# Features of graph 1 with a third buffer and bank, and thirteen slots for the experts' rows

**Trace summary.** The page is one execution under the profiler, slowest core; times in us unless marked ns, Lnnn a source line. Parts: engine busy times, 40 slices in busy tenths (PEclk is TensorE's granted clock), DMA queues, the critical chain, the costliest instruction groups (busy, mean ns, idle before and its releaser), DMA issues.

```text
span 2409.2 us, 36897 instructions
## 1 busy us (share of the span) xinstructions
PE 1989.9 (83%) x9787; PEld 1255.0 (52%) x9787; DVE 1851.8 (77%) x5336; ACT 826.4 (34%) x2023; POOL 1604.6 (67%) x1778
## 2 busy tenths in 40 slices
PE   5766787768989889888876787999998999899926
PEld 3534444445555555555543565665655555555515
DVE  7588999889999999999977974665555555555567
ACT  3431111113333323333313653444433444343313
POOL 0476777777777777666774636777777777777710
PEclk9988999789999989999988878999999999999968
DMA  6354444444444444444463002233222332222259
GB/s 196 105 142 112 127 125 128 128 130 128 124 125 122 125 121 117 119 120 117 116 167 113 5 7 58 71 79 86 66 70 71 94 70 66 68 70 67 65 192 355
DMA packets 159142, 263.13 MB, mean 109 GB/s; under 512 B 41783, under 2 KB 81525, under 8 KB 158933
## 3 DMA queue, kind: packets, MB, share of 16 engines
q0 software_dynamic: 61376, 124.22, 22.3%
q1 hardware_dynamic: 97556, 136.47, 17.7%
HBM read 219.59 MB, written 40.98 MB: 108 GB/s over the span
## 4 chain that ended last, share of the span: by engine, by line
PE 28%; DVE 14%; issue 11%; POOL 7%; DMA 2%; DVEq 1%; ACT 0%; ACTq 0%; SPq 0%
PE pb L1289 10%; PE pb L1303 9%; DVE x_sb L2509 4%; PE pb L1391 2%; POOL tab L724 2%; PE pb L1276 2%; POOL dl L724 2%; POOL early L724 2%; DVE big L1684 1%; PE pb L1407 1%; DVE x_sb L1942 1%; DMA big<-Y 1%; DVE Gb L1720 1%; DVEq L2644 1%; DVE adt L1690 1%
## 5 line engine op out<-in xcount | busy, mean ns | idle before, releaser
L790 POOL DMA_INDIRECT Gb<-table,idx x560 | 570.5, 1019 | 233.0 <-issue 153.0
L1303 PE MATMUL pb<-Gb,early 128*128 128x256 f32 x1568 | 396.9, 397 | 48.9 <-DVE idx L2578 48.9
L1289 PE MATMUL pb<-big,Gb 128*128 128x512 f32 (+1 forms) x832 | 413.5, 612 | 10.4 <-DVE acc L1843 9.7
L1391 PE MATMUL pb<-Gb,Sall 128*128 128x264 f32 x1120 | 354.9, 419 | 38.8 <-DVE big L1684 37.5
L1303 PEld LDWEIGHTS pb<-Gb,early 128*128 128x128 f32 x1568 | 289.5, 194 | 137.0 <-DVE idx L2578 62.6
L2509 DVE TENSOR_SCALAR x_sb<-iota,x_sb 128x394 bf16<-128x394 f16 x1024 | 360.1, 397 | 0.0
L790 POOL DMA_INDIRECT early<-table,idx x272 | 278.1, 1022 | 100.3 <-issue 74.3
L1276 PE MATMUL pb<-x_sb 128*128 128x394 bf16 x1024 | 298.2, 334 | 43.2 <-DVE x_sb L2509 40.0
L724 POOL DMA_INDIRECT dl<-table,idx x224 | 220.5, 984 | 87.4 <-issue 64.6
L867 ACT ACTIVATE early<-pb,b1c 128x512 f32<-128x512 f32 (+1 forms) x208 | 137.6, 662 | 399.5 <-PE pb L1289 399.2
L857 ACT ACTIVATE x_sb<-pb 128x512 f16<-128x512 f32 x256 | 152.9, 597 | 350.7 <-PE pb L1268 350.7
(11 more groups left out here) (468 smaller groups left out, 3136.1 us busy)
## 6 DMA issues: line engine op xcount, KB each, us to landing
Sall<-dlT SPq DMA_DIRECT2D x186, 256.0 KB, 3.4
Y<-idx SPq DMA_DIRECT2D x96, 256.0 KB, 2.2
big<-Y SPq DMA_DIRECT2D x16, 1024.0 KB, 11.2
x_sb<-in_x_dram SPq DMA_DIRECT2D x8, 1536.0 KB, 16.7
Gb<-table,idx POOLq DMA_INDIRECT x560
early<-table,idx POOLq DMA_INDIRECT x480
out_dram<-x_sb SPq DMA_DIRECT2D x24, 256.0 KB
Gb<-in_L_ffn_W_dram SPq DMA_DIRECT2D x8, 512.0 KB, 6.3
```

The lines of the kernel that those rows point to most:

```text
L790: g.indirect_dma_start(out=G1[i % 3][:, k, :], out_offset=None, in_=g1.table, in_offset=bass.IndirectOffsetOnAxis(ap=g1.idx[:, c:c + 1], a ...
L1289: t = pe.matmul(pbank[b][:, 0:nt * 128], W1s[:, w, k, f * 128:f * 128 + 128], xT[:, t0:t0 + nt, k * 128:k * 128 + 128], start=k == 0, stop ...
L1303: t = pe.matmul(pbank[b][:, 0:D], hh[:, bi % 2, f, j * 128:j * 128 + 128], W2s[:, w, f, :], start=f == 0, stop=f == 3)
L1391: t = pe.matmul(sbank[m % 3][:, 0:g1.R], S1[:, i % 2, k, :], G1[(i - 2) % 3][:, k, :], start=first, stop=last)
```

**Timings so far.**

- median time (three executions): 2412.19 us (2410.57 to 2414.98)
- profiled execution, its own time: 2410.95 us
- its span in the profile: 2409.2 us
- TensorE busy: 1989.9 us (83%)
- VectorE busy: 1851.8 us (77%)
- ScalarE busy: 826.4 us (34%)
- GpSimd busy: 1604.6 us (67%)
- DMA, mean over the span: 109 GB/s

**Computes.**

```python
h = (x @ W).reshape(N, H, C)                       # graph 1: H = 8, C = 32, x normalized
a_src = jnp.einsum('nhc,hc->nh', h, att_src)
a_dst = jnp.einsum('nhc,hc->nh', h, att_dst)
alpha = jax.nn.leaky_relu(a_src[src] + a_dst[dst], negative_slope=NEG_SLOPE)
...
msg = h[src] * attn[:, :, None]
out = jax.ops.segment_sum(msg, dst, num_segments=N)
...
topk_s, topk_i = jax.lax.top_k(scores, TOP_K)      # scores: graph 2, TOP_K = 2
w = jax.nn.softmax(topk_s, axis=-1)
out = jnp.zeros_like(x)
for ei in range(NUM_EXPERTS):                      # 4 experts
    g = jnp.where(topk_i == ei, w, 0.0).sum(-1)
    hh = jax.nn.gelu(x @ W1[ei] + b1[ei], approximate=False)
    out = out + g[..., None] * (hh @ W2[ei] + b2[ei])
```

**Modification.** In the first stage the transposed tile has three buffers instead of two and its product three PSUM banks instead of two. TensorE multiplies two tiles behind its transposes instead of one, ScalarE copies rows out three tiles behind instead of two, and VectorE copies the eight columns four tiles behind instead of two. The loops are longer by the steps that this takes. One of the four products that turn the sorted index after the loop uses another bank and waits for the eight columns of the first 47 tiles.

In the last stage the rows of Y have thirteen slots instead of ten. The three new ones are each made up of four pieces, one for each expert, in buffers that the edges of graph 2 used; each is loaded with four transfers of 256 KB. Before the first of them the queue waits for the last product of the edges of graph 2.

```diff
-        xTb = early[:, 2048:2560].rearrange("p (s k n) -> p s k n", s=2, k=2)
+        xTb = [z.rearrange("p (k n) -> p k n", k=2) for z in (early[:, 2048:2304], early[:, 2304:2560], big[:, 9984:10240])]
...
-        Yr = [z.rearrange("p (e t d) -> p e t d", e=4, t=2) for z in
-              [big[:, 2048 * n:2048 * n + 2048] for n in range(6)] +
-              [early[:, 2048 * n:2048 * n + 2048] for n in range(2)] +
-              [Gbf[:, 2048 * n:2048 * n + 2048] for n in range(2)]]
-        NY = len(Yr)
+        whole = ([big[:, 2048 * n:2048 * n + 2048] for n in range(6)] + [early[:, 2048 * n:2048 * n + 2048] for n in range(2)] +
+                 [Gbf[:, 2048 * n:2048 * n + 2048] for n in range(2)])
+        pieces = [idx1f[:, 512 * n:512 * n + 512] for n in range(3)] + [g1.dl[:, 0:512], g1.tab[:, 0:512], early[:, 4096:4608]]
+        pieces += [STb[:, 512 * n:512 * n + 512] for n in range(2)] + [g2.dl[:, 512 * n:512 * n + 512] for n in range(2)]
+        pieces += [g1.tmf[:, 0:1024].bitcast(f32), iota16[:, 0:1024].bitcast(f32)]
+        NW, NY = len(whole), len(whole) + len(pieces) // 4
+
+        def Y_at(n, ei):
+
+            k = n % NY
+            z = whole[k][:, 512 * ei:512 * ei + 512] if k < NW else pieces[4 * (k - NW) + ei]
+            return z.rearrange("p (t d) -> p t d", t=2)
+
+        def wait_y(e, n):
+
+            k = n % NY
+            e.wait_ge(l_y2[k], (16 if k < NW else 64) * (n // NY + 1) + y_base[k])
...
-        l_y2 = l_yr + l_x2[0:4]
+        l_y2 = l_yr + l_x2[0:4] + l_dr + [l_wa]
+        y_base = [0] * 6 + [32] * 4 + [16 * (NG1 // 2)] * 2 + [16 * 4]
...
-        map1_bank = ((5, 6), (7, 4))
+        map1_bank = ((5, 6), (7, 3))
...
-                sp.dma_start(Yr[n % NY][:, :, 0:k, :].rearrange("p e t d -> p e (t d)"),
-                             Y_d[n, :, :, 0:k * D].rearrange("e p c -> p e c")).then_inc(l_y2[n % NY], 16)
+                if n % NY < NW:
+                    sp.dma_start(whole[n % NY].rearrange("p (e c) -> p e c", e=4)[:, :, 0:k * D],
+                                 Y_d[n, :, :, 0:k * D].rearrange("e p c -> p e c")).then_inc(l_y2[n % NY], 16)
+                else:
+                    for ei in range(4):
+                        sp.dma_start(pieces[4 * (n % NY - NW) + ei][:, 0:k * D], Y_d[n, ei, :, 0:k * D]).then_inc(l_y2[n % NY], 16)
 
             for n in range(NY):
+                if n == NW:
+                    sp.wait_ge(main2["p_sm"], DONE2)
                 yload(n)
...
-            if 0 <= i - 2 < T:
-                m2 = m - 2
-                a.wait_ge(p_ft, m2 + 1)
-                if m2 >= 4:
-                    a.wait_ge(l_h[m2 % 4], 16 * (m2 // 4))
-                a.copy(asall[:, m2, 0:8], pbank[2 + m2 % 2][:, 256:264])
-                a.copy(hrow[m2 % 4], pbank[2 + m2 % 2][:, 0:q.R]).then_inc(a_hc, 1)
+            if 0 <= i - 3 < T:
+                m3 = m - 3
+                a.wait_ge(p_ft, m3 + 1)
+                if m3 >= 4:
+                    a.wait_ge(l_h[m3 % 4], 16 * (m3 // 4))
+                a.copy(asall[:, m3, 0:8], pbank[2 + m3 % 3][:, 256:264])
+                a.copy(hrow[m3 % 4], pbank[2 + m3 % 3][:, 0:q.R]).then_inc(a_hc, 1)
...
-            for i in range(T + 2):
+            for i in range(T + 3):
...
-            if 0 <= i - 1 < T:
-                i1, m1 = i - 1, m - 1
-                pe.wait_ge(v_xT, m1 + 1)
-                if m1 == 0:
+            if 0 <= i - 2 < T:
+                m2 = m - 2
+                pe.wait_ge(v_xT, m2 + 1)
+                if m2 == 0:
                     pe.wait_ge(s_fold, 1)
-                if m1 >= 2:
-                    pe.wait_ge(v_tw, m1 - 1)
-                col = xTb[:, i1 % 2, :, :]
+                if m2 >= 3:
+                    pe.wait_ge(v_tw, m2 - 2)
                 for k in range(2):
-                    t = pe.matmul(pbank[2 + m1 % 2][:, 0:M], col[:, k, :], Wx[:, k, :], start=k == 0, stop=k == 1)
+                    t = pe.matmul(pbank[2 + m2 % 3][:, 0:M], xTb[m2 % 3][:, k, :], Wx[:, k, :], start=k == 0, stop=k == 1)
                 t.then_inc(p_ft, 1)
...
-            for i in range(T + 1):
+            for i in range(T + 2):
...
             for n in range(2):
                 z3 = (tmp(4, f32, 896) if n == 0 else tmp(3, f32, 896)).rearrange("p (k n) -> p k n", n=128)
+                if n == 1:
+                    pe.wait_ge(v_tw, T - 2)
                 for h, k0 in enumerate((0, 4)):
...
-                    pe.wait_ge(l_y2[n % NY], 16 * (n // NY + 1 + (2 if n % NY >= 6 else 0)))
+                    wait_y(pe, n)
...
-                    pe.matmul(pbank[q % 2][:, 0:D], diag[:, q % 2, ei, :], Yr[n % NY][:, ei, j, :], start=ei == 0, stop=False)
+                    pe.matmul(pbank[q % 2][:, 0:D], diag[:, q % 2, ei, :], Y_at(n, ei)[:, j, :], start=ei == 0, stop=False)
...
-            for i in range(T + 2):
+            for i in range(T + 4):
...
                 if 0 <= i - 1 < T:
                     m1 = i - 1
                     v.wait_ge(p_tr, m1 + 1)
-                    if m1 >= 2:
-                        v.wait_ge(p_ft, m1 - 1)
-                    v.tensor_copy(xTb[:, m1 % 2, :, :], pbank[m1 % 2][:, 0:256].rearrange("p (k n) -> p k n", k=2)).then_inc(v_xT, 1)
-                if 0 <= i - 2 < T:
-                    m2 = i - 2
-                    v.wait_ge(a_hc, m2 + 1)
-                    v.tensor_copy(g1.tab[:, 16 * m2:16 * m2 + 8], pbank[2 + m2 % 2][:, 264:272]).then_inc(v_tw, 1)
+                    if m1 >= 3:
+                        v.wait_ge(p_ft, m1 - 2)
+                    v.tensor_copy(xTb[m1 % 3], pbank[m1 % 2][:, 0:256].rearrange("p (k n) -> p k n", k=2)).then_inc(v_xT, 1)
+                if 0 <= i - 4 < T:
+                    m4 = i - 4
+                    v.wait_ge(a_hc, m4 + 1)
+                    v.tensor_copy(g1.tab[:, 16 * m4:16 * m4 + 8], pbank[2 + m4 % 3][:, 264:272]).then_inc(v_tw, 1)
...
-                v.wait_ge(l_y2[n % NY], 16 * (n // NY + 1 + (2 if n % NY >= 6 else 0)))
+                wait_y(v, n)
...
-                        v.scalar_tensor_tensor(x_sb[:, ti, :], Yr[n % NY][:, ei, j, :], gate[:, ti, ei:ei + 1], x_sb[:, ti, :],
+                        v.scalar_tensor_tensor(x_sb[:, ti, :], Y_at(n, ei)[:, j, :], gate[:, ti, ei:ei + 1], x_sb[:, ti, :],
                                                ALU.mult, ALU.add).then_inc(v_out, 1)
```

**Predicted.** It bounded the features by TensorE's 17.0 us of waits, with its busy time a floor, and the last stage by VectorE's work, at most 7.4 us. 2412.2 - 4.5 - 6 = 2401.7 us; predicted 2402 us, range 2395 to 2409.

**After the run.** New time over old: 0.9913, so faster.

The kernel took 2393.44 us (2391.49 to 2394.34) where the kernel before, run beside it, took 2413.59 us: a ratio of 0.9913, 95% interval 0.9898 to 0.9928, or 20.2 us less. The profiled execution has a span of 2391.5 us; before it was 2409.2 us. So 17.7 us separate the two traces, and they come from two places. The index after the features (VectorE's first copy of the sorted index out of its bank) begins at 99.05 us instead of 114.44 us, 15.4 us sooner. From the first sum of the last stage to the end it takes 2391.5 - 2333.1 = 58.4 us instead of 2409.2 - 2344.0 = 65.2 us, 6.8 us less.

The account below looks back on a forecast made before the run.

Parts of the forecast that it names:

- both places: The features of graph 1, forecast to give 4.5 us, and the last stage, forecast to give 6 us.
- the features: Features of graph 1, 49 tiles, roughly 30 to 114 us: 4.5 us saved, of at most 17.0 us.
- the mechanism: In the features, a third buffer and bank let neither copy hold up the next tile; at most 17.0 us come back.
- a floor: In the features, TensorE's busy time, 18.38 of 20 us and 15.43 of 17 us, was taken not to shrink.
- the bound of 17.0 us: In the features, TensorE's waits for VectorE's copy of the transposed tile, 17.0 us, were the most that could come back.
- What VectorE does itself: In the features, around 40 to 56 us, the stage is VectorE's own work, which limits the gain.
- The last stage: Three more slots carry 3.15 MB, 8.0 us of transfer, into the hole; at most 7.4 us saved, 6 taken.
- The hole in the transfers before the first sum: Last stage, 2330 to 2345 us: ten slots full, gates not ready, DMA moves only 123 GB/s against 392 later.
- The way to a slower end: Last stage: three extra loads come late, ahead of the first stores, and the pipeline gives nothing; 2418 us, slower chance 0.05.
- The bound of 7.4 us: Last stage: VectorE limits, its 132 operations ending at 2395.7 us instead of 2403.1 us, so at most 7.4 us saved.
- That all later work shifts with the features: After the features, everything starts as much earlier as they end, 4.5 us, since the gathers wait for that end.
- the old sum: Whole kernel: 2412.2 us less 4.5 us for the features and 6 us for the last stage, giving 2401.7 us.

**Why the prediction was wrong.**

It gave 2402 us with a range of 2395 to 2409; the kernel took 2393.4 us, and 2389.4 us when it was timed again. The direction and both places were right. One term of the sum, the features, was far too small. (Tiles are counted from 0; "the index" is VectorE's first copy of the sorted index, which follows on the features.)

**The features: 4.5 us forecast, 15.4 us measured.** The index began at 99.05 instead of 114.44 us. The prediction named the mechanism (VectorE's copies no longer hold up the next tile) and took TensorE's idle time before the products, 17.0 us, as the most that could come back. The step that failed is the next one: it took TensorE's busy time as a floor, since TensorE showed 15.43 busy of 17 us near the end of the stage, and so counted only about a quarter of those 17.0 us. Where TensorE's clock was full, what set the pace was no engine's work but a loop through VectorE's program order: product, ScalarE's copy of the row, VectorE's copy of the eight columns, the index work behind that, VectorE's copy of the next transpose, product two tiles later. One turn of it, near 105 us, took 3.38 us for two tiles; afterwards products start 1.14 to 1.25 us apart. The rows that showed it were read but not added up: VectorE itself waited 12.1 + 10.4 us for ScalarE, and everything behind those waits in VectorE's program waited too. After the change these waits came to 2.9 us.

**The cause, by runs.** With that one small copy of VectorE put a step later, and nothing else changed, the index after the features began 11.7 us sooner (102.78 instead of 114.44 us) and the kernel took 2402.13 instead of 2411.60 us. With the third buffer and the third bank but the old order, the index began 1.5 us sooner and the kernel took 2409.06 us, a ratio of 0.9992 (0.9983 to 1.0002). So the new order on VectorE is the main cause of the outcome: 9.5 us of the kernel's time by itself. The rest of the features' part, namely the third buffer and bank with TensorE's, ScalarE's and VectorE's steps a tile further behind, adds 3.7 to 5.4 us at the index once that order is there. That the third bank does it is likely, since with the one copy moved the products waited 10.6 us for a bank, but no run shows it by itself. The features' part of the change alone took 2395.19 us, 16.4 of the 22.0 us that the two parts save when they are measured singly.

**Busy time was not a floor.** From 30 us to the index TensorE was busy 67.55 us before and 59.11 us after, with 292 and 293 instructions on record. So 8.4 of the 15.4 us came out of its busy time and only 7.0 us out of its idle time; that the gain stayed under the bound of 17.0 us was luck. Part of this is the clock. At tile 36 TensorE had waited 3.30 us for VectorE, and from 94 to 100 us its granted clock was 0.53, close to the lower of its two levels (1.2 and 2.4 GHz). It was busy all of these 6 us for 17 instructions, while after the change, at 1.00, 42 instructions took 8.00 us; its wait at tile 36 was 1.37 us then, and the clock did not fall. So the 15.43 us busy that the prediction read hold some 5 us of full but slow work.

At a full clock the difference is smaller: a tile cost 1.28 us of busy time from 100 to 112 us and costs 1.14 us after; why was not looked into. The clock alone does not make the gain: with one more product per tile under the old order it was 1.00 from 80 to 112 us, and the index began at 114.39 us. From tile 36 to tile 48 that run took 19.28 us, against 21.18 before and 13.99 after the change, net of the time that the added product takes. How much of the gain passes through the clock was not separated further.

The Trainium skill, in "Trainium Kernel Development and Optimization", section "Performance Expectations", calls matmul busy time a bad metric for how close a kernel is to roofline. By that rule the 91% busy of the stretch that the prediction read says little about what is left; the trace agrees, 67.55 against 59.11 us for the same stage.

**A stall counted nowhere.** Near 35 us ScalarE waited 4.32 us for a row to land in HBM, and VectorE, which was to copy tile 6, stood behind it for 3.08 us; after the change ScalarE still waits 3.50 us there, but VectorE does not. Tile 6 came 3.9 us sooner, which is a quarter of the 15.4 us. The prediction looked at the stage's steady part alone.

**What VectorE does itself was judged right.** From 40 to 56 us the statistics and the index fill VectorE (busy 14.70 of 16 us before), and the gain hardly grows there: 3.9 us at tile 6, 4.8 us at tile 14.

**The last stage: 6 us forecast, 6.8 us measured.** From the first sum to the end it took 58.4 instead of 65.2 us; with the slots alone 57.6 us, and the kernel 2405.99 instead of 2411.60 us. The hole in the transfers before the first sum (132 GB/s in the 14 us ahead of it) moved 359 GB/s, and the sums ran without a stop, in 52.7 us where 51.7 had been forecast. The way to a slower end that the prediction named, extra loads that come late and hold up the rest, did not show: the first sum follows the gate arithmetic after 15.05 us, 15.06 before. The bound of 7.4 us was a little low: it took VectorE's end from the last merged row of the chain, 2403.1 us, while three single operations followed to 2404.6 us.

**What arrived at the end.** That all later work shifts with the features was right in the medians: 17.0 us sooner at the index and 16.4 us in the time with the features' part alone. In one execution it can look otherwise: the stretch between varied from 2211.8 to 2220.0 us over eight profiles, in no order that the changes explain. With the measured terms in the old sum, 2412.2 - 15.4 - 6.8 = 2390.0 us, which lies between the two times measured.

**What to carry to other kernels.**

When several engines each wait a little for the next and none is full, follow one tile round until the path closes, and divide by the tiles that it spans; idle time of one engine does not bound the gain (8.4 of 15.4 us came out of TensorE's busy time here). Read the granted clock in short stretches before taking busy time as a floor: a mean of 0.86 hid 6 us at 0.53 here. A wait in an in-order engine also delays what stands behind it, so first ask which waiting copy could stand later in the program, and count buffers after that: here the order alone gave 11.7 us and the buffers alone 1.5 us. Before a load that waits for its consumer, look for a hole in the transfers and give it slots.

The Trainium skill, in "Perfetto Trace Analysis", section "Optimization Strategy", says that the same gap repeating on the engine that should be full can mean that there is not enough SBUF or PSUM for the next tile. If that had been the cause here, the third buffer and bank should have helped by themselves; with them alone the kernel took 2409.06 instead of 2411.60 us, a ratio of 0.9992 (0.9983 to 1.0002), so here it was not.

**What the runs showed of the hardware that was not expected.**

After a wait of 3.30 us TensorE's granted clock was 0.53 from 94 to 100 us, and TensorE, busy without a gap, did 17 instructions in these 6 us; at 1.00 it did 42 in 8 us. With the added product TensorE waited 2.84 us at the same place and the clock stayed at 1.00; tiles 36 to 48 went 1.9 us faster than before, but tile 36 came 1.75 us later and the index moved by 0.05 us only.

The middle of the kernel, from the index to the gate arithmetic, whose work none of these runs changed, took from 2211.8 to 2220.0 us in eight executions. That spread is more than the whole gain of the slots; a difference of a few us between two single traces there says nothing.
